# A two-layer adaptive-norm kernel on eight cores: new load order, fillers for TensorE, and expert 0's down product in float32

## The chip, the cores and the metric

One Trainium2 chip, all 8 cores; cores 0 to 3 are one die, 4 to 7 the other. The metric is the device time of the slowest core in microseconds, the median over runs of the same program. There are no transfers between cores: each core computes its own tokens.

## The reference

The input x has 2 sequences of 1024 tokens with 256 features, cond has one row of 256 per sequence. Two layers, cut to what is computed:

```
# layer 0: a gated recurrence over time, conditioned, then 14 experts, two per token
z = sigmoid(x_t @ W_z + h @ U_z + cond @ C_z + b_z)
r = sigmoid(x_t @ W_r + h @ U_r + cond @ C_r + b_r)
c = tanh(x_t @ W + (r * h) @ U + cond @ C + b)
h = (1 - z) * h + z * c
logits = h @ gate_w.T;  w = weights of the two best of softmax(logits)
moe = sum over the two of w * (gelu(h @ w1[e] + b1[e]) @ w2[e] + b2[e])
x = x + clip(h + moe, -100, 100)
# layer 1: mix with the condition, then a feed-forward with integer-rounded weights and values
y = mix(x, cond)
x = x + bitlinear(silu(bitlinear(y, w_gate)) * bitlinear(y, w_up), w_down)
```

A bitlinear rounds its weights to -1, 0, 1 times their mean magnitude, and its input to 8-bit integers by each row's largest magnitude.

## The kernel before, in words

Four cores share a sequence. Each core runs the whole recurrence over 1024 tokens (shifted by its place), in 4 blocks of 256, and keeps every fourth token for the experts: 256 tokens in two halves of 128. The engines are programmed one by one; the order on each is written out by hand, and semaphores tie them together.

**Load.** SyncE (line 270) asks for seven pieces of `head`, 512 KB each but the last (256 KB), cut by `CUTS` (line 89): conditioning weights of u and r; W_z and x block 0; conditioning weights of z and W; U_z and U; W_r and x block 1; x blocks 2 and 3; U_r. ScalarE's queue loads `small` (condition, biases, a mask; line 740). Then come seven small loads (lines 271 to 277) and the weights of experts 0 to 4 (line 279). VectorE multiplies the conditioning weights by the condition (`condition`, lines 1065 and 1067), TensorE sums them over partitions (line 432), VectorE adds biases (line 1040), and ScalarE forms guesses of the state from them (lines 745, 747); `guessed` (line 446) multiplies the guesses by U_z and U in float32. ScalarE makes the float16 upper parts of weights and x (`high_w` line 750, `high_x` line 754), VectorE the lower parts (`low_w` line 1056, `low_x` line 1031). The first product per gate is line 350, as nearly all matmuls of the recurrence.

**Rough passes.** The 4 blocks are done once from the guesses and then twice more in float16 (`rough_r`, `rough_z`, `rough_u`); a block is gates on ScalarE, a product and a scan (line 1114) on VectorE, products on TensorE.

**Exact passes.** A loop body computes three passes E, D and F: E anew, D and F as changes on top of sums that stay in PSUM. `project` adds W times x in three float16 parts, `exact` and `add` the recurrent terms; ScalarE reads the sums at line 813. At the end a verdict (`flag_sums`, `flag_products`, `verdict`, line 1332) decides if the body runs again; the body also holds the projections that a next body would need, and `unread` matmuls whose results nobody reads (line 425). Each engine leaves the loop after loading the written limit (lines 256 to 258). ScalarE and VectorE also split the matrices of experts 0 and 1 in the body (`early_split` line 843, `early_low` line 1302), and of expert 0's second matrix the lower part only behind the loop (`low_after(1)`, line 1302).

**Experts.** For each expert `up` (line 620) makes 24 matmuls from float16 upper and lower parts of weights and states, ScalarE applies gelu (line 946) and makes the upper part of the result (line 951), VectorE the lower (`hidden_low`, line 1444), `down` (lines 635 and 640) multiplies by the second matrix in three float16 terms, and `accumulate` (lines 1514, 1519) adds it with the token's gate. The matrices of experts to come are split by ScalarE (`high`, line 938) and VectorE (`low`, line 1448). The gates of the tokens come from `logits` (line 489) by a chain on VectorE (lines 1465 to 1486) with one step on ScalarE (line 958). The last expert's down product is float32 without a split (`last_down`, line 653). The layer-1 weights are rounded in between (`rounded` line 1505, `sign` line 966).

**Tail.** Mix (line 699), row maxima (line 1553), integers, transposes (line 709), gate and up products of 16 matmuls with 512 columns (line 716), silu (line 998), products (line 1575), row maxima (line 1581), rounding (lines 1009, 1603, 1589), transposes (line 724), copies (lines 1003, 1610), down product (line 733) and output (line 1614), in two halves of 128 tokens.

## Time and profile before

| what | us |
|---|---|
| median of 3 runs | 213.88 |
| lowest, highest | 213.45, 215.59 |
| the profiled execution | 214.05 |
| its longest span (core 5) | 212.5 |
| busy on core 5: TensorE, VectorE, ScalarE, GpSimd | 173.2, 170.1, 152.4, 9.4 |

The span runs from a core's first to its last instruction; the time includes some 1.5 us around it. PE is TensorE's matmuls, PEld its weight loads, DVE VectorE, ACT ScalarE, POOL GpSimd, SP SyncE. A row of the timeline gives start, duration, engine, line, operation, operands, count, and in brackets the idle time before it with what ended it. The granted clock is 1.00 at TensorE's full rate and 0.50 at half.

### The profile page before, as it was taken

What the parts mean: (1) busy time and instruction counts of PE and PEld (TensorE: products, weight loads), DVE (VectorE), ACT (ScalarE), POOL (GpSimd) and SP (SyncE); (2) the same over time, 40 slices, a digit from 0 to 9 for tenths busy, and PEclk for the clock granted to TensorE, in tenths of its full rate; (3) what the DMA queues carried; (4) which work ended last, traced back from release to release, by engine and by line L of the source; (5) the groups of instructions that cost most, each with busy time, mean ns of one, the idle gap of its engine ahead of it and who ended that gap; (6) DMA issues with size and microseconds to landing.
All of it is one profiled execution on the core that took longest, in us unless ns stands there. A gap on an engine that the chain in (4) does not pass through costs nothing.

```text
span 212.5 us, 4388 instructions; the slowest of 8 cores (208.5 to 212.5 us)
## 1 busy us (share of the span) xinstructions
PE 173.2 (82%) x1345; PEld 136.3 (64%) x1345; DVE 170.1 (80%) x317; ACT 152.4 (72%) x288; POOL 9.4 (4%) x24
## 2 busy tenths in 40 slices
PE   0257897996997779687689999999999999984654
PEld 0236674664886568443568779888888888861232
DVE  0352989899968899999877976999999999574682
ACT  2033887887687787857969876899988799953451
POOL 5000000000000000000000430030000000000000
PEclk9999999999999999999999999999999999998875
DMA  4999994000087000000007989445100000000001
GB/s 108 273 297 299 336 332 174 0 3 2 0 270 325 0 2 3 2 0 3 0 0 250 333 250 341 154 182 197 82 6 0 3 0 0 3 0 0 0 2 49
DMA packets 4801, 22.74 MB, mean 107 GB/s; under 512 B 926, under 2 KB 1324, under 8 KB 2604
## 3 DMA queue, kind: packets, MB, share of 16 engines
q1 hardware_dynamic: 4636, 22.47, 32.0%
q8 instruction: 11, 0.18, 0.3%
q14 instruction: 10, 0.08, 0.1%
q10 hardware_dynamic: 144, 0.01, 0.0%
HBM read 22.21 MB, written 0.26 MB: 106 GB/s over the span
## 4 chain that ended last, share of the span: by engine, by line
PE 61%; DVE 14%; issue 10%; ACT 9%; DMA 3%; DVEq 1%; PEld 0%; ACTq 0%; PEldq 0%
PE bank L350 18%; PE bank L620 17%; PE bank L635 10%; PE bank L640 5%; ACT room L813 4%; DMA small<-in_small 3%; PE bank L345 2%; PE bank L446 2%; DVE room L1239 1%; PE bank L432 1%; PE bank L716 1%; PE bank L425 1%; DVE room L1581 1%; DVE room L1269 1%; PE bank L733 1%
## 5 line engine op out<-in xcount | busy, mean ns | idle before, releaser
L350 PE MATMUL bank<-parts 128*128 128x256 f16 x216 | 30.2, 295 | 5.0 <-ACT parts L754 2.4
L620 PE MATMUL bank<-hT_hi,w_split_sb 128*128 128x256 f16 x224 | 33.6, 273 | 0.2 <-ACT room L951 0.2
L813 ACT ACTIVATE room<-bank,vb_act 128x256 f32<-128x256 f32 x64 | 25.8, 478 | 8.8 <-PE bank L350 8.5
L350 PEld LDWEIGHTS bank<-parts 128*128 128x128 f16 x216 | 22.3, 106 | 9.6 <-issue 5.5
L946 ACT ACTIVATE room<-bank,b_sb 128x256 f32<-128x256 f32 x56 | 23.1, 464 | 6.5 <-PE bank L620 6.5
L635 PE MATMUL bank<-w_split_sb,room 128*128 128x256 f16 x208 | 24.8, 272 | 0.0
L620 PEld LDWEIGHTS bank<-hT_hi,w_split_sb 128*128 128x128 f16 x224 | 21.9, 98 | 3.0 <-issue 0.5
L635 PEld LDWEIGHTS bank<-w_split_sb,room 128*128 128x128 f16 x208 | 20.1, 98 | 3.0 <-issue 0.5
L620 PE MATMUL bank<-hT_lo,w_split_sb 128*128 128x256 f16 x112 | 21.4, 273 | 0.0
L1448 DVE SCALAR_TENSOR_TENSOR w_split_sb<-main,w_split_sb 128x1024 f16<-128x1024 f32 x16 | 19.1, 1217 | 0.9 <-ACT w_split_sb L938 0.9
L1444 DVE TENSOR_TENSOR room<-room 128x1024 f16<-128x1024 f32 x13 | 16.1, 1240 | 3.3 <-ACT room L951 2.8
L951 ACT ACTIVATE room<-room 128x512 f16<-128x512 f32 x26 | 16.4, 630 | 2.4
L350 PE MATMUL bank<-state,parts 128*128 128x256 f16 x128 | 17.9, 272 | 0.0
L938 ACT ACTIVATE w_split_sb<-main 128x1024 f16<-128x1024 f32 x16 | 16.3, 1041 | 0.0
L1114 DVE TENSOR_TENSOR_SCAN state<-rough_room 128x515 f16<-128x515 f16 x12 | 14.7, 1226 | 0.4 <-issue 0.3
L350 PEld LDWEIGHTS bank<-state,parts 128*128 128x128 f16 x128 | 12.4, 98 | 3.2
L350 PE MATMUL bank<-pre_room,parts 128*128 128x256 f16 x80 | 11.5, 271 | 3.0 <-DVE pre_room L1229 2.4
L640 PE MATMUL bank<-w_split_sb,room 128*128 128x256 f16 x104 | 13.5, 273 | 0.3 <-DVE room L1444 0.3
L1519 DVE SCALAR_TENSOR_TENSOR room<-bank,room 128x256 f32<-128x256 f32 x26 | 11.4, 475 | 2.2 <-PE bank L640 2.2
L620 PEld LDWEIGHTS bank<-hT_lo,w_split_sb 128*128 128x128 f16 x112 | 11.0, 98 | 1.3
L350 PEld LDWEIGHTS bank<-pre_room,parts 128*128 128x128 f16 x80 | 7.3, 96 | 6.7 <-issue 5.1
L640 PEld LDWEIGHTS bank<-w_split_sb,room 128*128 128x128 f16 x104 | 10.1, 98 | 1.7 <-issue 0.5
(191 smaller groups left out, 302.2 us busy)
## 6 DMA issues: line engine op xcount, KB each, us to landing
main<-in_w SPq DMA_DIRECT2D x10, 1024.0 KB, 11.9
head<-in_w SPq DMA_DIRECT2D x4, 1024.0 KB, 7.9
head<-in_first SPq DMA_DIRECT2D x6, 512.0 KB, 10.5
pre_room<-in_wgT SPq DMA_DIRECT2D x1, 1024.0 KB, 6.9
pre_room<-in_wuT SPq DMA_DIRECT2D x1, 1024.0 KB, 10.6
pre_room<-in_wdT SPq DMA_DIRECT2D x1, 1024.0 KB, 12.6
head<-in_first SPq DMA_DIRECT2D x1, 256.0 KB, 11.9
x_res<-in_x_res SPq DMA_DIRECT2D x1, 256.0 KB
```

What stands on the lines that cost most here:

```text
L350: last = mm(half_of(bank, m), weights[:, gt, k, m * P:(m + 1) * P], values[:, k], start=(first and k + m == 0), stop=True, skip_group_chec ...
L620: last = mm(p_up[e % 2][half][:, f % 2 * TOK:(f % 2 + 1) * TOK], w1_part(e, part)[:, k, f * P:(f + 1) * P], states[:, k], start=(i + k == ...
L635: mm(p_dn(e, t), hid_hi[:, e % 2, f, t * P:(t + 1) * P], w2_part(e, part)[:, f], start=(t + part + f == 0), stop=False, skip_group_check=True)
L640: last = mm(p_dn(e, t), hid_lo[:, e % 2, f, t * P:(t + 1) * P], w2_part(e, 0)[:, f], start=False, stop=(f == KF - 1), skip_group_check=True)
L813: last = A(values[:, SCANS[f"{p}{b}"] % 4, m], half_of(held(gt, b), m), func, bias=bias[:, gt * KD + m:gt * KD + m + 1], scale=scale)
L938: A(w_part(e, which, 0), w_raw(e, which), ACT.Copy, scale=W_SCALE).then_inc(s["hi_made"], 1)
L946: A(hid[e % 2][:, f], p_up[e % 2][half][:, f % 2 * TOK:(f % 2 + 1) * TOK], ACT.Gelu, bias=b1_sb[:, e, f:f + 1], scale=1.0 / PRE_SCALE).the ...
L951: A(hid_hi[:, e % 2, 2 * half:2 * half + 2], hid[e % 2][:, 2 * half:2 * half + 2], ACT.Copy).then_inc(s["hid32_made"], 1)
L1114: V.tensor_tensor_scan(flat(state16[:, n % NBL])[:, 0:SPAN], flat(keep16[:, n % 3])[:, 0:SPAN], flat(taken16[:, n % 2])[:, 0:SPAN], 0.0, A ...
L1444: V.tensor_tensor(hid_lo[:, e % 2], hid[e % 2], hid_hi[:, e % 2], ALU.subtract).then_inc(s["hid_made"], 1)
L1448: V.scalar_tensor_tensor(out=w_part(e, which, 1), in0=w_raw(e, which), scalar=W_SCALE, in1=w_part(e, which, 0), op0=ALU.mult, op1=ALU.subt ...
L1519: V.scalar_tensor_tensor(out=acc[:, t], in0=p_dn(e, t), scalar=(gate_dn if e < NE - 1 else gate)[:, t, e:e + 1], in1=acc[:, t], op0=ALU.mu ...
```

## The change

- The seven pieces are cut anew. The first now holds all three gates' conditioning weights and what `small` held (774 KB; the separate load goes); then W_z and x block 0; U_z and W; U (256 KB); W_r and x block 1; U_r and x block 2; x block 3 (256 KB).
- ScalarE makes the upper parts of W_z and x block 0 before the guesses; VectorE does all three conditionings and biases first, and the lower parts of W_z and x block 0 around the two `cold` steps. TensorE sums the third gate's conditioning right behind the others. The guesses are bfloat16, and `guessed` reads the upper 16 bits of the float32 U as bfloat16.
- Two of three parts of `project(R_, 0)` come before the last `rough_u`, the third behind it, instead of at the head of the loop body; at the body's end `project(Z_, 0)` moves ahead of the last u change, `project(R_, 0)` is new there, and the 6 unread matmuls go. VectorE's flag steps move around the last take.
- Expert 0's down product is float32 from the unsplit matrix, as the last one's (`WHOLE`): its early split, late lower part, upper and lower hidden parts go. The logits of half 1 come between up(0) and up(1). `up` waits for the gelu of two experts before instead of the hidden upper part. The loads of experts 8 and 9 wait for expert 0's down product instead of hidden part 2.
- The last rounding of weights comes before the twelfth accumulation. In the tail 6 unread matmuls of 512 columns stand before the transposes, and 9 between the up products and the second transposes, in three groups with waits. The second half's maximum is taken before the first half's integers.

```diff
@@ names and cuts
-SPLITS = numbered("1 0 2 3")
+SPLITS = numbered("0 2 3")
+WHOLE = (0, NE - 1)
-        head = sb("head", [P, KD * T + 9 * KD * D])
-        CUTS = ((0, 1024), (1024, 2048), (2048, 3072), (4608, 5632), (3072, 4096), (5632, 6656), (4096, 4608))
+        head = sb("head", [P, KD * T + 9 * KD * D + 16])
+        CUTS = ((4608, 6144 + 4 * KD + EDGE), (0, 1024), (2048, 3072), (3072, 3584), (3584, 4608), (1024, 2048), (6160, 6672))
...
-        guess, guess_r, guess_rh = (sb(name, [P, KD]) for name in ("guess", "guess_r", "guess_rh"))
+        guess, guess_rh = (sb(name, [P, KD], BF16) for name in ("guess", "guess_rh"))
+        guess_r = sb("guess_r", [P, KD])
...
-        wx_in, cw_in, x_in, u_in = {Z_: 1, U_: 2, R_: 4}, {U_: 0, R_: 0, Z_: 2}, (1, 4, 5, 5), {Z_: 3, U_: 3, R_: 6}
+        wx_in, x_in, u_in = {Z_: 1, U_: 2, R_: 4}, (1, 4, 5, 6), {Z_: 2, U_: 3, R_: 5}
@@ SyncE
-            sp.wait_ge(s["hid_made"], 2)
+            sp.wait_ge(s["late_low"], 1)
+            sp.wait_ge(s["dn_made"], NT)
@@ TensorE
-                        last = mm(p_guess[gt][:, m:m + 1], uw[:, gt, k, m * P:(m + 1) * P], ...
+                        last = mm(p_guess[gt][:, m:m + 1], uw_bf[:, gt, k, m * P:(m + 1) * P], ...
...
             condition(R_)
+            condition(Z_)
...
-                    if n == 0 and gt == Z_:
-                        condition(Z_)
-                    if n == 0 and gt == U_:
-                        guessed(Z_)
-                        guessed(U_)
+                    if n == 0 and gt != R_:
+                        guessed(gt)
...
+            pe.wait_ge(s["rg_s"], FIRST - NBL - 1)
+            pe.wait_ge(s["w_lo_made"], 3)
+            project(R_, 0, (0, 1))
             rough_u(FIRST - 1)
...
+            project(R_, 0, (2,))
             no_take()
...
-                project(R_, 0)
                 exact(R_, 0)
...
                 add("F", Z_, 3)
+                pe.wait_ge(s["gates_made"], READ["RF3"])
+                project(Z_, 0)
+                no_take()
                 add("F", U_, 3)
...
                 logits(0)
-                project(Z_, 0)
-                no_take()
+                pe.wait_ge(s["gates_made"], READ["UF2"])
+                project(R_, 0)
...
                 project(U_, 0)
-                unread(6)
...
-            def last_down():
+            def whole_down(e):
...
-            logits(1).then_inc(s["logits_made"], 1)
             pe.wait_ge(s["hT_low"], 1)
             up(0, 0)
             up(0, 1)
+            logits(1).then_inc(s["logits_made"], 1)
             up(1, 0)
             up(1, 1)
...
+            def unread_wide(bank, count):
+                values = w_part(NE - 2, 1, 0)[:, 0:512]
+                for _ in range(count):
+                    mm(bank[:], w1_part(NE - 2, 0)[:, 0, 0:P], values, start=True, stop=True, skip_group_check=True)
+            unread_wide(banks[5], 3)
+            pe.wait_ge(s["x_chain"], NT + 2)
+            unread_wide(banks[5], 3)
...
+            pe.wait_ge(s["sg_made"], 2)
+            unread_wide(banks[2], 4)
+            pe.wait_ge(s["h_chain"], 1)
+            unread_wide(banks[2], 2)
+            pe.wait_ge(s["h_chain"], 3)
+            unread_wide(banks[2], 3)
@@ ScalarE
-            act.dma_start(small[:], a["small"]).then_inc(s["ld_c"], 16)
...
+            high_w(Z_)
+            high_x(0)
             act.wait_ge(s["vb_chain"], 1)
             A(guess[:], vb[:, U_ * KD:(U_ + 1) * KD], ACT.Tanh).then_inc(s["guess_made"], 1)
...
-            high_w(Z_)
-            high_x(0)
             high_w(U_)
...
-                early_split(1)
                 early_split(0)
...
-                    if e == NE - 1:
+                    if e in WHOLE:
                         continue
@@ VectorE
             condition(1, R_)
+            condition(2, Z_)
             bias(0, U_)
             bias(1, R_)
+            bias(2, Z_)
...
-            low_w(0, Z_)
-            low_x(0)
-            condition(2, Z_)
-            bias(2, Z_)
...
             cold(0, Z_)
+            low_w(0, Z_)
             cold(1, U_)
+            low_x(0)
...
                 scan("F", 2)
+                flag_sums()
                 take("F", 3)
-                flag_sums()
+                flag_products()
                 edge32("F", 3)
-                flag_products()
...
-            low_after(1).then_inc(s["late_low"], 1)
...
-            hidden_low(0)
             low(2, 0)
...
+                if e == 12:
+                    rounded(2, 0)
+                    rounded(2, 1)
                 accumulate(e)
...
             product(0, 1)
+            largest(0)
             steps(0)
             product(1, 0)
             product(1, 1)
+            largest(1)
```

## Rows read from the trace of the kernel before

**Rows 1.** Spans and mean granted TensorE clock of the cores.

```profile
core 3: 208.5 us, clock 0.974
...
core 5: 212.5 us, clock 0.974
```

**Rows 2.** The page's chain that ended last, shares by engine.

```profile
PE 61%; DVE 14%; issue 10%; ACT 9%; DMA 3%; DVEq 1%; PEld 0%; ACTq 0%; PEldq 0%
```

**Rows 3.** Timeline of core 5, load stage: start, duration, instruction, idle before it.

```profile
8.19 0.35 DVE L1065 TENSOR_SCALAR cond_rows<-head,small 128x256 f32<-128x256 f32 x1 [6.78 <-DMA small<-in_small]
...
9.28 1.84 PE L432 MATMUL bank<-ones,cond_rows 128*128 128x1 f32 x8 [9.28 <-DVE cond_rows L1067]
...
12.97 1.01 PE L350 MATMUL bank<-parts 128*128 128x256 f16 x4 [1.85 <-ACT parts L754]
...
18.04 1.84 PE L446 MATMUL bank<-guess_rh,head 128*128 128x1 f32 x8
...
20.30 0.84 ACT L770 ACTIVATE room<-bank,vb_cand 128x256 f16<-128x256 f32 x2 [0.86 <-DVE vb_cand L1052]
...
21.80 8.57 PE L350 MATMUL bank<-parts 128*128 128x256 f16 x52 [1.91 <-ACT parts L750]
```

**Rows 4.** Line 270, time to landing: pieces one to three, then three and four.

```profile
DMA to landing us min/median/max: 6.8/9.1/9.9
...
DMA to landing us min/median/max: 9.9/10.6/11.3
```

**Rows 5.** Timeline of core 5, last rough product and first exact block.

```profile
50.94 0.38 PE L345 MATMUL bank<-pre_room,ident_in 128*128 128x512 f16 x1 [0.95 <-DVE pre_room L1163]
...
52.54 1.47 PE L350 MATMUL bank<-parts 128*128 128x256 f16 x12 [0.76 <-PEq L508]
...
54.98 0.84 ACT L813 ACTIVATE room<-bank,vb 128x256 f16<-128x256 f32 x2 [0.64 <-PE bank L350]
...
61.17 0.69 DVE L1239 SCALAR_TENSOR_TENSOR room<-room 128x512 f32<-128x512 f32 x1 [0.89 <-ACT room L813]
```

**Rows 6.** Timeline of core 5, end of the exact passes and first experts.

```profile
103.55 0.60 PE L350 MATMUL bank<-pre_room 128*128 128x256 bf16 x4 [1.80 <-DVE pre_room L1232]
...
106.63 0.22 DVE L1332 SCALAR_TENSOR_TENSOR far<-far,moved 128x1 f32<-128x1 f32 x1
...
109.73 0.51 PE L489 MATMUL bank<-gwT,hT_all 128*128 128x14 f32 x4
...
110.42 1.23 DVE L1302 SCALAR_TENSOR_TENSOR w_split_sb<-main,w_split_sb 128x1024 f16<-128x1024 f32 x1 [1.11 <-DVEq L258]
...
118.75 0.60 PE L620 MATMUL bank<-hT_hi,w_split_sb 128*128 128x256 f16 x4 [0.21 <-ACT room L951]
```

**Rows 7.** The chain in order of time, 98 to 126: start, duration, what.

```profile
110.25 3.95 PE bank L620 x36
```

**Rows 8.** Core 5 by stretch: PE, PEld, DVE, ACT, POOL busy (count), clock, DMA, GB/s.

```profile
125.00:187.00 62.00, 61.91 (x547) 54.03 (x545) 56.16 (x69) 53.95 (x91) 2.06 (x4) 1.00 0.28 95
191.30:194.70 3.40, 0.99 (x7) 0.37 (x5) 2.38 (x10) 0.86 (x3) 0.00 (x0) 1.00 0.00 0
194.70:198.10 3.40, 3.12 (x8) 1.20 (x9) 0.75 (x1) 1.40 (x4) 0.00 (x0) 0.50 0.00 0
198.10:201.50 3.40, 2.02 (x10) 0.69 (x7) 2.33 (x5) 1.76 (x3) 0.00 (x0) 1.00 0.00 0
204.90:212.50 7.60, 4.10 (x23) 2.31 (x20) 2.90 (x9) 1.42 (x3) 0.00 (x0) 0.50 0.10 35
```

**Rows 9.** Timeline of core 5, last down product and tail.

```profile
185.36 3.62 PE L653 MATMUL bank<-head,room 128*128 128x256 f32 x16
...
199.51 1.22 DVE L1581 TENSOR_REDUCE room<-main 128x1 f32<-128x1024 f32 x1
...
203.35 0.78 PE L724 MATMUL bank<-ident_bf,main 128*128 128x128 bf16 x8 [3.23 <-DVE main L1589]
...
205.35 0.81 ACT L1009 ACTIVATE main<-main,round_up,room 128x512 f32<-128x512 f32 x1 [0.44 <-DVE room L1585]
```

More of the change, by code:

```diff
@@ L116, in build @@
         w2_part = lambda e, part: w_part(e, 1, part).rearrange("p (k c) -> p k c", k=KF)
-        small = sb("small", [P, KD + 3 * KD + EDGE])
+        small = cut(head, 12 * KD * D, KD + 3 * KD + EDGE)
         cond_col, bias_sb = cut(small, 0, KD), cut(small, KD, 3 * KD)
@@ L445, in guessed @@
                     for k in range(KD):
-                        last = mm(p_guess[gt][:, m:m + 1], uw[:, gt, k, m * P:(m + 1) * P], (guess if gt == Z_ else guess_rh)[:, k:k + 1],
+                        last = mm(p_guess[gt][:, m:m + 1], uw_bf[:, gt, k, m * P:(m + 1) * P], (guess if gt == Z_ else guess_rh)[:, k:k + 1],
                                   start=(k == 0), stop=(k == KD - 1), skip_group_check=True)
@@ L613, in up @@
                 if e > 1:
-                    pe.wait_ge(s["hid32_made"], 2 * (e - 2) + half + 1)
-                for f in (2 * half, 2 * half + 1):
-                    for i, (part, states) in enumerate(((0, hT_hi), (1, hT_hi), (0, hT_lo))):
-                        if (e, f, i) == (0, 0, 2):
-                            pe.wait_ge(s["hT_low"], NT + 1)
-                        for k in range(KD):
-                            last = mm(p_up[e % 2][half][:, f % 2 * TOK:(f % 2 + 1) * TOK], w1_part(e, part)[:, k, f * P:(f + 1) * P],
-                                      states[:, k], start=(i + k == 0), stop=(i == 2 and k == KD - 1), skip_group_check=True)
+                    pe.wait_ge(s["gelu_made"], KF * (e - 2) + 2 * half + 2)
+                columns = (2 * half, 2 * half + 1)
+                terms = ((0, hT_hi), (1, hT_hi), (0, hT_lo))
+                in_turn = [(f, i) for f in columns for i in range(3)]
+                if (e, half) == (0, 0):
+                    in_turn = [(f, i) for f in columns for i in range(2)] + [(f, 2) for f in columns]
+                for f, i in in_turn:
+                    part, states = terms[i]
+                    if (e, f, i) == (0, 0, 2):
+                        pe.wait_ge(s["hT_low"], NT + 1)
+                    for k in range(KD):
+                        last = mm(p_up[e % 2][half][:, f % 2 * TOK:(f % 2 + 1) * TOK], w1_part(e, part)[:, k, f * P:(f + 1) * P],
+                                  states[:, k], start=(f % 2 + i + k == 0), stop=(i == 2 and k == KD - 1), skip_group_check=True)
                 last.then_inc(s["up_made"], 1)
@@ L679, in _ @@
             for e in range(NE):
-                if e == NE - 1:
-                    last_down()
-                    break
-                down(e)
+                if e in WHOLE:
+                    whole_down(e)
+                else:
+                    down(e)
                 if e == 8:
@@ L757, in _ @@
             high_x(0)
+            act.wait_ge(s["vb_chain"], 1)
+            A(guess[:], vb[:, U_ * KD:(U_ + 1) * KD], ACT.Tanh).then_inc(s["guess_made"], 1)
+            act.wait_ge(s["vb_chain"], 2)
+            A(guess_r[:], vb[:, R_ * KD:(R_ + 1) * KD], ACT.Sigmoid).then_inc(s["guess_made"], 1)
             high_w(U_)
@@ L1546, in _ @@
                     rounded((e - 8) // 2, e % 2)
-                if e == 12:
-                    rounded(2, 0)
-                    rounded(2, 1)
             for t in range(NT):
```

63 lines of the change are left out of this document (29 added, 34 removed).

## The prediction

> **What bounds the kernel now.** I read the spans of the cores first, then the chain that ended last, then the timeline of the slowest core, stage by stage. The cores span 208.5 to 212.5 us and core 5 is the longest [rows 1]; all times below are its own. By the chain, 61% of the span is TensorE, 14% VectorE, 10% issue, 9% ScalarE [rows 2]. That average hides four different stages.
>
> In the load stage (0 to 32 us) nothing is full. VectorE starts the conditioning rows at 8.19, TensorE sums two gates from 9.28 to 11.12, the first product waits until 12.97, the second guess product (float32) runs from 18.04 to 19.88, the first tanh starts at 20.30, and the third gate's product at 21.80 starts the stream of matmuls [rows 3]. It is a chain of latencies behind the first landed piece. The rough and exact passes (32 to 110) are a chain over three engines with short waits. The experts are full: TensorE is busy 61.91 of 62.00 us [rows 8]. The tail is a chain again, and there TensorE's clock fell to half [rows 8].
>
> **Load phase.** The first piece grows from 512 to 774 KB: it takes in the third gate's conditioning weights and what the small DMA on ScalarE's queue brought. The first three pieces (512 KB each, issued 1.1, 1.5, 2.0) landed 6.8, 9.1 and 9.9 us after issue, so at 7.9, 10.6 and 11.9; the fourth, issued at 2.4, at 13.7 [rows 4]. Reading the new pieces off that curve by their summed bytes: the first (774 KB) at 9.3, the second (1286 KB) at 11.3, the third (1798 KB) at 12.8, the fourth (2054 KB) at 13.7. The bounds of the first are 8.6 (the extra 262 KB at the pace of the third piece, 512 KB in 1.3 us) and 10.6 (it needs all that two pieces needed).
>
> Conditioning then starts near 9.4 instead of 8.2. Before, TensorE followed it by 1.1 us and took 0.92 us a gate [rows 3]; now three gates run from 10.5 to 13.3. ScalarE splits the first weights and states before the guesses (11.4 to 12.6), so the product for z starts at 13.3 and takes 1.0 as before [rows 3]. The guessed product followed at 1.84 us in float32; as four narrow bfloat16 matmuls no row shows it. The nearest rows are the 0.11 us of a wide float16 matmul [rows 7], so 0.45, and the 1.84 as it was. I take 0.45: the 1.84 is 8 recorded passes for 4 float32 matmuls [rows 3], and sixteen-bit operands take one each. So: z product to 14.3, guess to 14.75, u product to 15.75, guess to 16.2; the tanh starts about 0.4 later at 16.6, as it did before (19.88 to 20.30), and the third product 1.5 after it, at 18.1 [rows 3]. Gain 3.7 us; with the outer bounds of both unknowns (landing -0.7 and +1.3, guesses twice 1.4) it is -0.4 to 4.4. VectorE now has two splits (0.7 each) in front of its first rough step; the stretch behind is paced by ScalarE, so I charge nothing; if that cover is gone, 0.5. Matmuls run at half speed early (1.01 us for 4 [rows 3], against 3.95 for 36 later [rows 7]); the stream of 52 speeds up in its own time, which can move the sum by 0.4 either way.
>
> The Trainium skill, "DMA: Bandwidth & Descriptors", section "How a descriptor splits into AXI transactions", says that a descriptor that doesn't start on a 256-byte boundary also fetches the unused bytes ahead of it. The new rows of 6188 bytes start off such a boundary, the old rows of 4096 did not. By it the first piece moves about 4% more, an estimate of 0.1 us on the landing. No row of before has such a piece.
>
> **First exact product moved up.** TensorE idled 0.95 us before the last rough product, waiting for VectorE (50.94) [rows 5]. Two of three parts of the r projection (eight matmuls, 0.9) go into that hole, the third behind it, so of the 1.47 us at 52.54 [rows 5] about 0.9 leaves the path and 0.45 stays ahead of the loop. ScalarE's early copy of expert 0's second matrix (1.0) goes too, else ScalarE would be late: it waited only 0.64 before the first gate at 54.98 [rows 5]. VectorE waited 0.89 for the candidate at 61.17 [rows 5], so an earlier gate passes straight on: gain 0.9, bounds 0 (VectorE's own queue holds) and 1.3.
>
> **End of the exact passes.** The z projection (12 matmuls, 1.4) and the padding go into TensorE's 1.80 us wait before the last u change at 103.55 [rows 6]; it just fits. The flag sums ahead of the last take bring the verdict (106.63) 0.1 earlier. The r projection and the u projection fill the rest up to the exit, six unread matmuls go. The exit itself waits for the written limit and its load, so TensorE can't start the experts before about 109.4, against 109.73 for the logits now [rows 6]. Gain 0.1; on cores whose clock fell here it may be more.
>
> **Expert 0.** Now up(0), up(1) are 48 matmuls at 0.11 (36 took 3.95 [rows 7]) = 5.3, the logits of token half 1 (0.5) sit in their middle, and the whole float32 down product is 16 recorded passes in 3.62, as the last expert's [rows 9]. 109.4 + 5.3 + 0.5 + 3.6 = 118.8. Before, the third expert's up started at 118.75 [rows 6]. The split version cost 24 matmuls, 2.6 us: float32 loses 1.0 there and the reordering gives 0.7 back. VectorE loses two steps of 1.23 (the late split at 110.42 and hidden_low(0)) but starts its gating chain 1.0 later, as the logits come later. Its split of the third expert's weights then ends near 118.3, just ahead of TensorE. Net 0, bounds -0.7 and +0.8. From there each expert is the same and TensorE is full, so the loads of experts 8 and 9, asked for some 2 us sooner, bring nothing; rounding ahead of the twelfth accumulation only brings the first half of the last result sooner (0.5), and the second half decides.
>
> **Tail.** Between 191.3 and 194.7 TensorE was busy 0.99 us, and then its clock was at 0.50, the 1.2 GHz level, for 194.7 to 198.1: 8 wide matmuls took 3.12 there, the rest of the sixteen 2.02 in the next stretch at 1.00, the 2.4 GHz level [rows 8]. So 0.43 against 0.22 each. The path to the first maximum (199.51) runs through six of them and the silu behind: 6 x 0.21 = 1.3. Six unread wide matmuls (0.22 each) now fill two holes ahead, 1.3 us of work in a stretch that had 0.99. They sit in waits for VectorE and delay nothing. If the clock holds, gain 1.3, else 0.
>
> The last part is less kind. The second token half's maximum (1.22 [rows 9]) now goes ahead of the first half's rounding. So the first transposes start 1.3 later than 203.35, ScalarE copies them later, and its rounding of the second half (205.35) is 0.9 later [rows 9]. About 0.4 returns, as the last eight matmuls no longer stand so close. So +0.5 with the clock low as now (0.50 from 204.9 on, with 4.10 us busy in 7.6 [rows 8]); if the nine new unread ones hold it up, eight last matmuls and the transposes save 1.1, so -0.6. There are still 2.5 us without TensorE work after the nine; now the idle before the fall was 3.23 [rows 9]. I take +0.2.
>
> **Sum.** -3.7 - 0.9 - 0.1 + 0 - 1.3 + 0.2 = -5.8. The profiled execution took 214.05 (its span 212.5 and 1.5 around it): 208.25. The median of the three runs is 0.17 lower, so I predict 208.1.
>
> **Rivals.** (A) The load gain comes out at half: the first piece lands with the old second one (10.6) and the narrow products take 0.7 each instead of 0.45. For it: the first 8 us moved bytes unevenly, and every step hangs on this landing; against: the pieces that follow came 1.3 to 1.8 us apart. Gain 1.9 instead of 3.7: 209.9.
>
> (B) The clock falls in the tail all the same. For it: the fillers cover 1.3 of some 2.4 idle us; against: at 198.1 to 201.5, with 2.02 us busy, the clock stayed for the next stretch [rows 8]. It costs the 1.3 and the 0.3 between +0.2 and +0.5: 209.7. The Trainium skill, "TensorE: Matmul & The Clock Gate", section "Part 4: PE-mode transpose", says that transposes don't count as busy in the way matmuls do. By it the transposes of the last stage hold nothing up, and the last stage goes at half clock: that alone is +0.3, 208.4. The trace agrees so far, the clock being low over the last transposes.
>
> (C) The slowest core loses more in its waits than I see and gets it all back, for instance a TensorE exit at 108.8 and full clock to the end: 208.1 - 0.6 - 0.8 = 206.7.
>
> (D) Slower: a second body of the exact passes. The guesses are rounded to bfloat16, so the rough passes start elsewhere; if the verdict's test of the last change fails on one core, that core runs the body again, from 52.5 to 109.7, 57 us [rows 5, 6]: 265. It decides at the threshold of that test. Against it: two rough rounds and three exact passes lie between. The profile doesn't show the margin.
>
> (E) The change does nothing where I count it: the float32 expert and the later logits cost the 0.8 of their bound, the first product's 0.9 is eaten by VectorE, and (A) and (B) hold: 208.1 + 0.8 + 0.9 + 1.8 + 1.6 = 213.2, the same within 1%.
>
> **Chances.** Forecast 0.60, (A) 0.14, (B) 0.12, (C) 0.08, (D) 0.03, (E) 0.03. One per cent (2.1 us) is about what a measurement of this kernel can tell. All but (D) and (E) are faster by more than that; (A) and (B) together come to 211.5, close to the bound, so I move 0.02: faster 0.92, same 0.05, slower 0.03. The range goes from 205.9 (C and a little load gain more) to 210.6 (A with part of B).
>
> **What would show it.** Right: first conditioning row near 9.4, stream of matmuls from about 18, first gate of the loop 0.9 closer to the last rough product, the third expert's up 8.6 to 9.4 after the loop's exit, clock at 1.00 for all sixteen wide matmuls. Wrong: a first row after 10.5; a VectorE or ScalarE wait that has taken the place of the 0.89; two bodies; TensorE waiting for VectorE's split before the third expert; a clock of 0.50 at the sixteen.

## The result, and the profile after

The changed kernel takes 206.85 us, the median, against 213.55 for the kernel before in the same comparison; the ratio is 0.967, with the interval 0.961 to 0.973. The forecast was 208.1 with a range of 205.9 to 210.6. Executions in which one die ran at a lower clock (of the changed kernel those of 216.46 and 226.73 us) are in the medians, but not in the ratios and not in the mean spans below. In the profiled execution (206.57 us) core 3 is the longest, no longer core 5 [rows 1]. Spans and mean granted clock of the changed kernel's cores:

```profile
core 3: 204.8 us, clock 0.975
...
core 5: 202.8 us, clock 0.992
```

The longest span changes its core from one execution to the next, so the gain is read stage by stage. The table takes eight landmarks from each core's timeline (first conditioning row; third gate's product; first take of the exact passes; written limit; third expert's up; last down product; first maximum; end of span). The first two columns are the slowest core of each profiled execution, the others the mean of all eight cores of one.

```
us from landmark to landmark     core 5   core 3   mean of eight cores
                                 before   after    before  load alone  after
start -> first conditioning row    8.19     7.42     6.36     6.61      6.81
-> third gate's product           13.61     7.68    13.62     7.85      7.89
-> first take of the exact passes 39.37    38.00    39.13    38.80     37.68
-> written limit                  46.85    47.40    47.23    46.87     47.16
-> third expert's up              10.73    10.76    10.87    10.92     10.76
-> last down product              66.61    66.63    66.62    66.62     66.62
-> first maximum                  14.15    12.89    14.17    14.16     12.89
-> end                            13.00    14.02    12.39    12.48     13.01
end                              212.51   204.80   210.40   204.30    202.83
```

Two of the eight stages carry the gain: 5.7 us up to the third product and 1.3 in the tail. The passes give 1.45 more ahead of the first take; the first row comes 0.45 later, and the last stage gives 0.6 back, 1.0 between the two slowest cores. The load stage first, core 5 again, as in [rows 3]; timeline of the changed kernel:

```profile
7.34 0.35 DVE L1088 TENSOR_SCALAR cond_rows<-head 128x256 f32<-128x256 f32 x1 [5.93 <-DMA head<-in_first]
...
8.43 2.69 PE L437 MATMUL bank<-ones,cond_rows 128*128 128x1 f32 x12 [8.43 <-DVE cond_rows L1090]
...
10.99 1.01 PE L355 MATMUL bank<-parts 128*128 128x256 f16 x4
...
11.88 0.25 PE L451 MATMUL bank<-guess,head 128*128 128x1 bf16 x4
...
12.01 1.01 PE L355 MATMUL bank<-parts 128*128 128x256 f16 x4
...
12.82 0.29 PE L451 MATMUL bank<-guess_rh,head 128*128 128x1 bf16 x4
...
13.52 0.84 ACT L795 ACTIVATE room<-bank,vb_cand 128x256 f16<-128x256 f32 x2
...
15.02 7.50 PE L355 MATMUL bank<-parts 128*128 128x256 f16 x52 [1.92 <-ACT parts L771]
```

The two guessed products are 0.25 and 0.29 us, and the u product starts 0.13 after the first of them. Before, the second took 1.84 [rows 3]. From the first row to the stream of 52 matmuls it is 7.68 instead of 13.61.

The front of the exact passes, to be read against [rows 5] (last rough product, third part of the projection, first gate, first take):

```profile
43.62 0.38 PE L350 MATMUL bank<-pre_room,ident_in 128*128 128x512 f16 x1
...
44.27 0.60 PE L355 MATMUL bank<-parts 128*128 128x256 f16 x4
...
46.38 0.84 ACT L838 ACTIVATE room<-bank,vb 128x256 f16<-128x256 f32 x2 [0.31 <-PE bank L355]
...
52.58 0.69 DVE L1262 SCALAR_TENSOR_TENSOR room<-room 128x512 f32<-128x512 f32 x1 [0.72 <-ACT room L838]
```

From the last rough product to the first gate it is 2.76 us, where it was 54.98 - 50.94 = 4.04, and to the first take 8.96 instead of 10.23. Further on, the exit of the passes, answering to [rows 6]:

```profile
99.32 0.25 DVE L1359 TENSOR_SCALAR limit<-bank 1x1 int32<-1x1 f32 x3
...
100.72 0.78 PEld L632 LDWEIGHTS bank<-hT_hi,w_split_sb 128*128 128x128 f16 x8 [1.10 <-issue]
100.75 1.03 PE L632 MATMUL bank<-hT_hi,w_split_sb 128*128 128x256 f16 x8 [0.85 <-DVE hT_lo L1448]
...
106.35 3.62 PE L665 MATMUL bank<-main,room 128*128 128x256 f32 x16
```

The whole float32 down product of expert 0 takes 3.62, as the last one did [rows 9], and the third expert's up follows 10.76 us after the limit; it was 10.73.

The tail by stretch on core 3, to be read against [rows 8] (PE, PEld, DVE, ACT, POOL busy with counts, clock, DMA share, GB/s), and two stretches of its exact passes:

```profile
79.00:82.40 3.40, 1.42 (x11) 0.78 (x9) 3.16 (x5) 3.31 (x10) 0.00 (x0) 1.00 0.00 0
82.40:86.00 3.60, 3.60 (x17) 2.14 (x16) 2.96 (x8) 2.23 (x6) 0.00 (x0) 0.53 0.00 0
187.50:191.00 3.50, 3.49 (x17) 1.61 (x18) 1.72 (x3) 2.41 (x5) 0.00 (x0) 1.00 0.00 0
191.00:194.00 3.00, 2.33 (x10) 0.61 (x8) 2.73 (x5) 1.86 (x3) 0.00 (x0) 1.00 0.01 3
194.00:198.00 4.00, 1.84 (x13) 1.39 (x14) 3.14 (x8) 1.72 (x4) 0.00 (x0) 0.64 0.00 0
198.00:203.00 5.00, 3.69 (x21) 2.39 (x19) 1.73 (x4) 0.81 (x2) 0.00 (x0) 0.61 0.08 26
```

The sixteen wide matmuls (187.5 on) now run at 1.00, the 2.4 GHz level. The clock falls behind them, over the last products, and it also fell once inside the exact passes, at 82.4, behind a stretch with 1.42 us of TensorE work. The fall in the exact passes is new on the slowest core and costs it 0.55 us (47.40 against 46.85). And the last part, against [rows 9]:

```profile
190.78 1.22 DVE L1601 TENSOR_REDUCE room<-main 128x1 f32<-128x1024 f32 x1
...
192.11 0.15 DVE L1606 TENSOR_SCALAR room<-room 128x1 f32<-128x1 f32 x1
...
194.05 1.22 DVE L1601 TENSOR_REDUCE room<-main 128x1 f32<-128x1024 f32 x1
...
195.75 1.01 PE L751 MATMUL bank<-ident_bf,main 128*128 128x128 bf16 x8 [2.26 <-DVE main L1612]
...
197.17 1.87 PE L760 MATMUL bank<-parts,main 128*128 128x256 bf16 x8 [0.41 <-ACT main L1027]
```

The second maximum stands ahead of the transposes, which start 4.97 us after the first maximum; it was 3.84.

### The profile page after: what moved, and what is told of

It reads as the page before. It is cut to its first block, busy times and chain, and to the rows that moved or that the text cites. A ratio compares the mean times of both kernels' runs of the same rounds, so it can differ in the third digit from the quotient of the medians.

```text
span 204.8 us, 4393 instructions; the slowest of 8 cores (201.3 to 204.8 us)
## 1 busy us (share of the span) xinstructions
PE 174.5 (85%) x1350; PEld 136.8 (67%) x1350; DVE 167.3 (82%) x315; ACT 150.7 (74%) x285; POOL 9.4 (5%) x24
## 4 chain that ended last, share of the span: by engine, by line
PE 67%; DVE 11%; issue 9%; ACT 8%; DMA 3%; DVEq 1%; ACTq 0%
PE bank L355 20%; PE bank L632 18%; PE bank L647 10%; PE bank L652 5%; ACT room L838 3%; PE bank L665 3%; DMA head<-in_first 3%; PE bank L350 3%; PE bank L760 2%; PE bank L430 2%; PE bank L437 1%; DVE room L1292 1%; DVE room L1262 1%; ACT rough_room L789 1%; DVE pre_room L1237 1%
## 5 line engine op out<-in xcount | busy, mean ns | idle before, releaser
L355 PE MATMUL bank<-parts 128*128 128x256 f16 x228 | 32.0, 295 | 2.5 <-ACT parts L771 1.9
L355 PEld LDWEIGHTS bank<-parts 128*128 128x128 f16 x228 | 23.5, 106 | 7.4 <-issue 3.0
L647 PE MATMUL bank<-w_split_sb,room 128*128 128x256 f16 x192 | 22.9, 272 | 0.0
L647 PEld LDWEIGHTS bank<-w_split_sb,room 128*128 128x128 f16 x192 | 18.5, 98 | 2.7 <-issue 0.4
L1467 DVE TENSOR_TENSOR room<-room 128x1024 f16<-128x1024 f32 x12 | 14.8, 1231 | 3.2 <-ACT room L975 3.0
L975 ACT ACTIVATE room<-room 128x512 f16<-128x512 f32 x24 | 15.1, 630 | 2.2
L355 PE MATMUL bank<-pre_room,parts 128*128 128x256 f16 x80 | 12.6, 294 | 2.2 <-DVE pre_room L1252 1.7
L652 PE MATMUL bank<-w_split_sb,room 128*128 128x256 f16 x96 | 12.4, 273 | 0.0
L355 PEld LDWEIGHTS bank<-pre_room,parts 128*128 128x128 f16 x80 | 8.0, 104 | 6.3 <-issue 4.1
L1292 DVE TENSOR_TENSOR_SCAN room<-room 128x515 f32<-128x515 f32 x8 | 9.8, 1226 | 1.0 <-DVE room L1262 0.5
```

The lines of the kernel that those rows point to most:

```text
L355: last = mm(half_of(bank, m), weights[:, gt, k, m * P:(m + 1) * P], values[:, k], start=(first and k + m == 0), stop=True, skip_group_chec ...
L647: mm(p_dn(e, t), hid_hi[:, e % 2, f, t * P:(t + 1) * P], w2_part(e, part)[:, f], start=(t + part + f == 0), stop=False, skip_group_check=True)
L652: last = mm(p_dn(e, t), hid_lo[:, e % 2, f, t * P:(t + 1) * P], w2_part(e, 0)[:, f], start=False, stop=(f == KF - 1), skip_group_check=True)
L975: A(hid_hi[:, e % 2, 2 * half:2 * half + 2], hid[e % 2][:, 2 * half:2 * half + 2], ACT.Copy).then_inc(s["hid32_made"], 1)
L1292: scan_ = V.tensor_tensor_scan(flat(state(p, b))[:, 0:SPAN], flat(keep[:, n % 4])[:, 0:SPAN], flat(taken[:, n % 3])[:, 0:SPAN], 0.0, ALU.m ...
L1467: V.tensor_tensor(hid_lo[:, e % 2], hid[e % 2], hid_hi[:, e % 2], ALU.subtract).then_inc(s["hid_made"], 1)
```

## The experiments

Times are medians; "ratio" is to the kernel before, with its interval. "Mean core" is the mean of the eight cores, of their spans over a kernel's timed runs, or of a stretch in its profiled execution; by chance it moves less than the slowest core. The mean span is 203.0 for the changed kernel. Experiments 2, 3, 4 and 8 were measured in one comparison, in which the kernel before took 215.05 us (213.37 to 217.39), 1.0 to 1.5 more than in the others. Their ratios count as unclear, so I compare these four with the changed kernel, by times and spans.

**1. The load phase alone.** The kernel before with the new cuts, the new order on the engines and the bfloat16 guesses, and nothing else:

```diff
-                        last = mm(p_guess[gt][:, m:m + 1], uw[:, gt, ...
+                        last = mm(p_guess[gt][:, m:m + 1], uw_bf[:, gt, ...
             condition(U_)
             condition(R_)
+            condition(Z_)
```

> The kernel before with the new load phase alone. Theory (a chain of latencies behind the first piece, shortened once and for all): from the first conditioning row to the stream of matmuls 7.7 us instead of 13.6, the stages behind it unchanged, time about 5.5 us under before, ratio near 0.975. Rival (the shift is partly given back, as the later stages wait for weights or clock): the same 7.7 at the front, but some later stage longer, and 3 us or less under before.

Measured: 208.46 us, ratio 0.976 (0.973 to 0.979). The kernel before took 213.88 in this comparison. So the load phase is 5.4 us of the 7.0 between 213.88 and the changed kernel's 206.85, and I had put it at 3.7. The column "load alone" above says where: 5.8 from the first row to the third product, less 0.25 on the first row itself, and nothing given back later.

**2. The guesses in float32 again**, in the new order:

```diff
-                        last = mm(p_guess[gt][:, m:m + 1], uw_bf[:, gt, ...
+                        last = mm(p_guess[gt][:, m:m + 1], uw[:, gt, ...
```

> The changed kernel with the two guessed products in float32 again (weights read as float32, guess in float32); the load order and the places of the products stay. Theory (the guessed product for z lies between the z product and the u product on TensorE, the one for u ahead of the guessed tanh, both on the chain to the stream of matmuls): each took 0.24 to 0.29 us in bfloat16 and 1.84 in float32, so the stream starts 1.6 us later if the z guess is hidden behind the wait for the u weights and 3.1 later if it is not: 208.5 to 210.0 us, ratio 0.975 to 0.982. Rival (the guesses were hidden and the load's gain is its order alone): the stream starts within 0.5 us of 7.7 after the first conditioning row, 206.9 to 207.4.

Measured: 208.74 us, ratio 0.973 (0.965 to 0.981). Timeline of core 5 of this variant:

```profile
10.10 1.01 PE L355 MATMUL bank<-parts 128*128 128x256 f16 x4
...
10.99 1.84 PE L451 MATMUL bank<-guess,head 128*128 128x1 f32 x8
...
12.69 1.01 PE L355 MATMUL bank<-parts 128*128 128x256 f16 x4
...
13.50 1.71 PE L451 MATMUL bank<-guess_rh,head 128*128 128x1 f32 x8
```

Both lie on the chain: the u product waits for the first, the tanh for the second. The third product comes 10.76 us after the first row on the mean core, against 7.89. So 2.9 of the 5.7 us of this stage are the type of two tiny products. The other 2.8 are what is left: the place of the products, the order on the engines and the new pieces together, which weren't tried one by one. The mean core is 2.5 us longer, the slowest 1.9.

**3. A bigger first piece.** Another 256 KB (x block 1) moved into it, 1030 KB in all:

```diff
-        CUTS = ((4608, 6144 + 4 * KD + EDGE), ... (3584, 4608), ...
+        CUTS = ((4096, 6144 + 4 * KD + EDGE), ... (3584, 4096), ...
```

> The changed kernel with the second block of states (256 KB) moved from the fifth piece into the first, which grows from 774 to 1036 KB; nothing else moves. Theory of the forecast (a piece lands by its summed bytes, 512 KB in 1.3 us at the best pace of the timeline before): first conditioning row 0.65 to 1.3 us later than in the changed kernel on the mean core, 7.5 to 8.1 instead of 6.8, and the time 0.6 to 1.3 us longer, 207.5 to 208.2. Rival (the first landing hangs on a fixed latency, not on bytes: 262 KB more brought 0.45 us in the change): row 0.2 to 0.5 us later, 207.0 to 207.3.

Measured: 207.87 us, ratio 0.968 (0.960 to 0.976). The first row comes at 7.84 on the mean core, 1.03 later than in the changed kernel, and the mean span over the timed runs is 0.7 longer. So the forecast's pace, bytes that cost 0.65 to 1.3 us for some 260 KB, holds for this step. For the step that the change made the first row seems to say less: 0.25 (load alone, 6.61 against 6.36) to 0.45 (after, 6.81). But in the kernel before, the row waited for two loads [rows 3]. Both were issued at 1.1; size and time to landing on core 5:

```profile
head<-in_first SPq DMA_DIRECT2D x1, 512.0 KB, 6.8
small<-in_small ACTq DMA_DIRECT2D x1, 5.5 KB, 7.0
```

The small load landed 0.2 us behind the piece on all eight cores, and so held the first row back on each. The pieces themselves landed, on the mean core, at 6.00 before, 6.50 in the load phase alone and 6.71 in the changed kernel: 0.5 to 0.7 us for the 262 KB, near the lower end of the forecast's pace. The row followed the landing by 0.36 before and by 0.10 after, so dropping the small load gave about 0.26 back.

**4. The three edits around the exact passes undone.**

```diff
-            project(R_, 0, (0, 1))
             rough_u(FIRST - 1)
...
+                project(R_, 0)
                 exact(R_, 0)
...
-                pe.wait_ge(s["gates_made"], READ["RF3"])
-                project(Z_, 0)
-                no_take()
                 add("F", U_, 3)
```

> The changed kernel with three of its edits undone: the r projection of the first exact product stands at the head of the exact passes again, ahead of it nothing, the z and r projections of the last steps stand at their old places, and the flag sums follow the last take. Theory (the projection fills a wait of TensorE and leaves the path): from the first rough step to the first take of the exact passes +0.9 to +1.2 us on every core, 52.0 to 53.1 on the mean core, and the slowest core 0.9 to 1.4 us longer than in the changed kernel, 207.8 to 208.3 (ratio to before 0.972 to 0.974). If the clock of TensorE falls again in the last exact pass (before it stood at 0.50 for 102 to 108 us in six of eight cores, in the changed kernel nowhere), it was the moved projections that held it up, and the exit comes another 0.3 to 0.5 later. Rival (VectorE's own queue holds that stretch, so the first exact product was free): same as the changed kernel within 0.3 us, 206.9.

Measured: 208.82 us, ratio 0.973 (0.967 to 0.979), 1.97 longer than the changed kernel; its mean core is 2.2 longer. From VectorE's step ahead of the last rough product to the first gate it is 4.59 us on every core, where the changed kernel has 3.42: 1.17 us. The rest, 1.2 on the mean core, is at the exit. Timeline of core 7 of this variant, its slowest:

```profile
97.05 0.66 PE L355 MATMUL bank<-pre_room 128*128 128x256 bf16 x4 [1.81 <-DVE pre_room L1251]
...
99.07 2.72 PE L355 MATMUL bank<-parts 128*128 128x256 f16 x12
...
101.88 2.64 PE L355 MATMUL bank<-parts 128*128 128x256 f16 x12
...
105.65 1.04 PE L628 MATMUL bank<-hT_hi,w_split_sb 128*128 128x256 f16 x8
```

TensorE waits 1.81 us for VectorE; behind that the two projections take 2.72 and 2.64 where 1.47 is usual [rows 5], and the experts start 3.60 us after the limit. On the cores whose clock held it was 1.72, in the changed kernel 1.44 on all eight. In the kernel before six of eight cores showed the clock at 0.50 between the last u change and the exit, in the changed kernel none. What I had booked as 0.1 is worth about 1.2 here (11.97 against 10.76 from the limit to the third expert). On the three cores whose clock held it is 11.04, so 0.28 is the order itself and the rest the clock. The three edits were undone together, so that it was the z projection in the 1.81 that held the clock is likely, not shown.

That the kernel before had the same falls and still reached the third expert after 10.87 is a matter of expert 0. With its split product TensorE waits for VectorE before the third expert, if it comes early. Core 0 of experiment 1, whose clock held:

```profile
110.65 1.03 PE L640 MATMUL bank<-w_split_sb,room 128*128 128x256 f16 x8 [0.45 <-DVE room L1441]
```

There four cores start the experts 1.7 us after the limit and four 2.5 to 2.6, and the third expert comes after 10.92 on all eight. With the float32 product there is nothing left to hide in: from the first matmul of the experts to the third expert's up it is 9.32 to 9.33 us on all eight cores, in this variant and in the changed kernel, and a later exit is paid in full. Experiment 5 has the fourth case, and with it the two edits can be told apart.

**5. Expert 0 as before,** split, with its lower parts:

```diff
-WHOLE = (0, NE - 1)
...
-                if e in WHOLE:
-                    whole_down(e)
+                if e == NE - 1:
+                    last_down()
+                    break
```

> The changed kernel with expert 0 as before: split down product, early split and late lower part, logits of half 1 ahead of up(0). Theory of the prediction (net 0): from the written limit to the third expert's up 10.7 to 10.8 us, as in both kernels, time the same as the changed kernel within 0.3 us. Rival (the float32 product is what lets VectorE keep up): that stretch 11.5 us, time 0.8 us longer.

Measured: 206.48 us, ratio 0.966 (0.964 to 0.969). From the limit to the third expert's up it is 10.92 on the mean core, against 10.76. TensorE starts the experts 1.33 us after the limit and then waits 0.76 for VectorE's lower part of expert 0 (0.67 on one core). So what float32 costs TensorE comes back as a wait for VectorE that goes. And with the split product the new exit brings nothing, 10.92 here and 10.92 in experiment 1 with the old one, while with float32 it is 10.76 against 11.97. Float32 alone, with the old exit, would have cost 1.05 us. The time is 0.4 us less than the changed kernel's and the mean core 0.4 more (203.4), so neither is ahead.

**6. Without the fifteen unread wide matmuls.**

```diff
-            unread_wide(banks[5], 3)
-            pe.wait_ge(s["x_chain"], NT + 2)
-            unread_wide(banks[5], 3)
...
-            unread_wide(banks[2], 4)
```

> The changed kernel without the 15 unread wide matmuls of the tail. Theory (they hold TensorE's clock): granted clock 0.50 in part of the sixteen wide matmuls on most cores, last down product to first maximum 14.1 us instead of 12.9, time 1.3 us longer than the changed kernel. Rival (the clock holds by itself now that the tail starts at another moment): 12.9 and no change.

Measured: 206.92 us, ratio 0.968 (0.966 to 0.970). The time, then, shows nothing; the trace does. Core 1 of this variant by stretch, then its timeline:

```profile
183.00:186.50 3.50, 1.08 (x7) 0.45 (x5) 2.38 (x10) 0.82 (x2) 0.00 (x0) 0.96 0.00 0
186.50:190.00 3.50, 3.22 (x9) 1.22 (x10) 0.75 (x1) 1.50 (x4) 0.00 (x0) 0.55 0.00 0
```

```profile
186.78 5.01 PE L728 MATMUL bank<-parts,main 128*128 128x512 bf16 x16 [0.42 <-ACT main L1002]
```

The sixteen take 5.01 us here and 3.61 in the changed kernel. On the mean core the first maximum comes 13.98 us after the last down product, against 12.89, and the mean span is 204.1 against 203.0. By stages the six ahead are worth 1.1 us on the mean core and the nine behind 0.5 (13.50 against 13.01 in the last stage). Part of it doesn't reach the span: in the profiled execution of this variant fewer clock falls lay in the exact passes (46.90 on the mean core against 47.16), and the longest span was 204.8 in both kernels.

**7. The second maximum back** behind the first half's rounding:

```diff
             def steps(t):
                 one = slice(t, t + 1)
+                dve.wait_ge(s["hh_made"], 2 * t + 2)
+                V.tensor_reduce(h_max[:, one], sg[:, t], ...
...
             product(0, 1)
-            largest(0)
             steps(0)
             product(1, 0)
             product(1, 1)
-            largest(1)
```

> The changed kernel with the second half's maximum behind the first half's integers again. Theory (the new order delays ScalarE's rounding of the second half): first maximum to the last output row 9.6 us or less on the slowest core instead of 10.6 to 11.4, first transposes 3.8 after the maximum instead of 5.0, time 0.9 us shorter. Rival (the order is neutral, the clock decides): 10.4 and more on cores whose clock is at 0.50, time the same within 0.3.

Measured: 205.16 us, ratio 0.959 (0.956 to 0.962), better than the changed kernel. Timeline of core 5 of this variant, the last part:

```profile
192.20 1.52 ACT L1033 ACTIVATE main<-main,round_up,room 128x512 f32<-128x512 f32 x2 [1.14 <-DVE room L1606]
...
194.00 0.78 PE L751 MATMUL bank<-ident_bf,main 128*128 128x128 bf16 x8 [0.94 <-DVE main L1610]
...
194.17 1.21 DVE L1602 TENSOR_REDUCE room<-main 128x1 f32<-128x1024 f32 x1
...
195.23 1.09 PE L760 MATMUL bank<-parts,main 128*128 128x256 bf16 x8 [0.44 <-ACT main L1027]
...
198.40 1.03 PE L760 MATMUL bank<-parts,main 128*128 128x256 bf16 x8 [0.51 <-ACT main L1027]
```

TensorE now waits 0.94 us, not 2.26, and the two groups of eight last matmuls take 1.09 and 1.03; the first group took 1.87 on core 3 of the changed kernel. From the first maximum to the end it is 11.73 to 11.78 us on all eight cores, against 12.22 to 14.02. Even the cores of the changed kernel whose clock held (12.22) are 0.5 slower: that is the order itself, as I had put it. The rest comes with the idle time: with the new order the clock falls behind the 2.26 us, with the old one it holds behind the 0.94.

**8. The same without the nine late fillers.**

```diff
-            unread_wide(banks[2], 4)
-            pe.wait_ge(s["h_chain"], 1)
-            unread_wide(banks[2], 2)
-            pe.wait_ge(s["h_chain"], 3)
-            unread_wide(banks[2], 3)
```

> The changed kernel with the second maximum back behind the first half's rounding (205.16 us with all fillers) and without the nine unread matmuls behind the sixteen wide ones; the six ahead of them stay. Theory (the nine hold the clock at 2.4 GHz over the last products): first maximum to end 11.75 us with them on every core, 12.2 to 13.0 without, as in the kernel before, so 205.6 to 206.4. Rival (the order alone brought the 1.7 us, the nine nothing): 11.75 stays, 205.2.

Measured: 205.16 us, ratio 0.955 (0.948 to 0.963). The last part takes 11.73 to 12.73 by core, 12.20 on the mean one: the nine hold the clock, for 0.45 us of the mean core (its mean span is 202.1 against 201.7), but that is below what the time shows.

**9 to 11. A filled hole in the exact passes,** beside the variant of 7 and the changed kernel, in one comparison. In the variant of 7 the clock had fallen at this hole on five of the eight cores (the expectation says six) and on a sixth at an earlier one:

```diff
                 add("D", R_, 2)
+                pe.wait_ge(s["gates_made"], READ["UF1"])
+                unread(5, held(U_, 1))
                 pe.wait_ge(s["last_taken"], ENDS["F1"])
                 unread(5)
```

> The variant with the second maximum back (205.16 us), and five more unread matmuls in the exact passes: TensorE stands idle there for 1.98 us until VectorE's take of F1, and six of eight cores show the clock at 0.50 in the stretch behind that idle time. The five write the bank of the candidate for block 1, which ScalarE has read by then, and take 0.22 us each, 1.1 in all, inside the 1.98. Theory (the idle time brings the fall, and the fall costs 0.65 to 1.6 us of the exact passes, which take 46.7 us from the first take to the written limit in the cores without it and 47.4 to 48.4 in the others): 46.7 to 47.0 on every core, the mean core 0.7 shorter and the slowest about 0.9: 204.0 to 204.6 us. Rival (the fall moves to the next idle time, or the five delay the matmuls behind them): stage at 47.4 or more in several cores still, 205.0 to 205.5.

> The variant with the second maximum back behind the first half's rounding, once more, beside the changed kernel on one chip and in more rounds. If its 1.7 us are its own: ratio to before 0.956 to 0.962 and 1.3 to 1.9 us below the changed kernel. Rival (half of it was the choice of runs): less than 0.9 us below.

> The changed kernel itself, as the measure for the two beside it: 206.5 to 207.2 us, ratio to before 0.965 to 0.970; from first maximum to end 12.2 to 14.0 us by core, and the clock at 0.50 for one stretch of the exact passes in about half of the cores.

Measured: hole filled 204.73 us, ratio 0.956 (0.953 to 0.959); second maximum back 205.17, 0.959 (0.956 to 0.962); changed kernel 206.76, 0.966 (0.963 to 0.969). By 7 and by this comparison the order of the second maximum is worth 1.6 us. The filled hole is a half miss. By stretch, core 0 of the variant of 7 behind its hole, then core 2 of the filled one at the earlier place, with its waits there:

```profile
77.30:80.70 3.40, 1.52 (x13) 0.91 (x10) 2.97 (x6) 3.40 (x10) 0.00 (x0) 1.00 0.00 0
80.70:84.10 3.40, 3.25 (x11) 1.55 (x12) 3.02 (x6) 1.23 (x4) 0.00 (x0) 0.50 0.00 0
```

```profile
63.80:67.20 3.40, 1.59 (x14) 1.00 (x12) 3.06 (x7) 2.87 (x7) 0.00 (x0) 1.00 0.00 0
67.20:70.60 3.40, 3.40 (x18) 2.35 (x17) 2.98 (x5) 2.51 (x5) 0.00 (x0) 0.50 0.01 2
```

```profile
63.55 0.60 PE L355 MATMUL bank<-pre_room 128*128 128x256 bf16 x4 [0.82 <-DVE pre_room L1311]
64.86 0.60 PE L355 MATMUL bank<-pre_room,parts 128*128 128x256 f16 x4 [0.71 <-DVE pre_room L1254]
...
67.00 0.86 PE L355 MATMUL bank<-pre_room 128*128 128x256 bf16 x4 [1.11 <-DVE pre_room L1257]
```

The fall at 80 is gone on all eight cores, and five of them run the exact passes in 46.72 to 46.75 us. The other three lose the clock earlier, at 67, behind waits of 0.82, 0.71 and 1.11 us close together, and pay 1.6 for it (48.35 to 48.39). The mean core is 0.55 shorter than in the variant of 7; in the time the intervals of the two overlap, so only the step from the changed kernel is shown. Filling the earlier waits too wasn't tried.

## Why the prediction was right or wrong

**The load phase** had the right mechanism and the wrong size: the term was -3.7 and measured -5.4. The chain was the one I wrote down (row, conditioning, z product, guess, u product, guess, tanh, third product), and from the tanh to the third product it took 1.5 us, as forecast. Two things in it were off. From the first row to the third product I had 8.7, and it took 7.68: about half of that 1.0 is the guesses, charged at 0.45 each, where the rows say 0.25 and 0.29 and the u product starts 0.13 behind the first; the rest is a z product 3.65 us after the row instead of 3.9, and a u product that takes 0.8 and not 1.0 of the chain. The other 0.75 is on the first row: I put it 1.2 us later (8.19 to 9.4), and on the mean core it moved by 0.25 to 0.45. I had the landing 1.4 later (7.9 to 9.3) and it moved by 0.5 to 0.7; the 0.26 between the two is the small load that went (experiment 3). The 1.4 came from the landing curve of core 5, whose first row was the latest of all eight (8.19; the mean was 6.36), and in the later executions other cores were the latest. The Trainium skill, "DMA: Bandwidth & Descriptors", "How a descriptor splits into AXI transactions", says that a descriptor off a 256-byte boundary also fetches the unused bytes ahead of it, and the forecast's estimate from that was 0.1 us. Its 4% is the most that a row of 6188 bytes can fetch in vain (252 bytes), and the mean over the rows about half of that, again an estimate. No run here can show it: eleven executions with this same first piece landed it at 6.47 to 6.72 us on the mean core.

**First exact product:** -0.9, measured -1.17 on every core, inside its bounds. The gate comes 1.28 sooner behind the last rough product, which itself starts 0.1 later behind the matmuls put ahead of it. The third part of the projection, which I had left on the path with 0.45, runs at 44.27, in the wait of TensorE's queue that was 0.76 before [rows 5] and is 0.35 now, so nearly all of the 1.47 left the path.

**End of the exact passes:** -0.1, and against the kernel before it measured about that (10.87 to 10.76, together with expert 0's edit). But undone alone it costs 1.2: the kernel before hid a late exit behind expert 0's wait for VectorE, and the float32 product took that cover away (experiments 4 and 5). "On cores whose clock fell here it may be more" was the clause that mattered; that it hangs on expert 0 the forecast didn't see.

**Expert 0:** 0, and it is -0.16 to the third expert's up and nothing in the time. TensorE starts the experts 1.44 us after the limit (forecast 109.4 - 108.0) and the third expert's up comes after 10.76 (forecast 118.8 - 108.0).

**The tail's clock:** -1.3, measured -1.28 on the mean core and -1.26 between the slowest. Here the first half of rival B fell: all sixteen wide matmuls ran at 1.00.

**The last part:** +0.2, measured +0.6 on the mean core and +1.0 between the slowest. This is the step that failed. The order cost its 0.5, but I then counted in part on the nine fillers to hold the clock up (+0.2, between +0.5 and -0.6). With the second maximum in front TensorE stands 2.26 us without work behind them. I had that idle time in the forecast, at 2.5, and weighed it too lightly: the clock fell on six of eight cores behind it. The gain of 0.6 was there only in the other order (12.39 before, 11.75 in experiment 7). The Trainium skill, "TensorE: Matmul & The Clock Gate", "Part 4: PE-mode transpose", says that transposes don't count as busy as matmuls do, and by it rival B had the last stage at half clock. The changed kernel agrees with that over its first group of last products (1.87 us on core 3). In experiment 7 the last products ran at full clock (1.09 and 1.03 us) with transposes ahead of each, so the result of that rule didn't show; whether transposes count, no run here tells.

**Not in the forecast:** the clock fall inside the exact passes, +0.55 on the slowest core. It had been in the kernel before too, on two of its eight cores, but not on core 5, the one that the forecast was read from. On the mean core it is no loss (47.16 against 47.23).

In sum the forecast was 5.8 us of gain, and the runs give about 7. The load phase gave 1.7 more than its term; the small gains and losses behind it nearly cancel. Rival A (half the load gain) was wrong in direction. C's 206.7 is nearest to the measured time, but not for its reasons: neither an exit at 108.8 on the old scale nor full clock to the end brought it. No core ran a second body (D), and VectorE did not eat the first product's gain (E).

## What to carry to other kernels

Where TensorE waits in a chain of engines, its clock is part of the price of a wait: what you put into the wait can be worth more than what it removes from elsewhere, and an edit that lengthens a wait can cost the clock over the stage behind it. Take a slow core's landing time from all cores, not from the one that ended last, and read a sum of stages on the mean core: the slowest of eight hid a gain of 1.1 us. What an edit is worth depends on the edits beside it: the new exit was worth nothing while the next stage had a wait that hid the late one (10.92 us both ways), and 1.2 us without that wait. Small products in float32 on a latency chain are worth a look at their type: two of them were 2.9 us here.

## What the runs showed of the hardware

The clock fell behind waits of TensorE in five places (waits of 1.8 to 3.2 us, and once 0.82, 0.71 and 1.11 close together), and whether it fell at one of them differed between cores that ran the same instructions: in the variant of 7 the exact passes took between 46.7 and 48.4 us by core. With the largest hole filled, three cores fell at one that had rarely shown before. And the first piece landed, on the mean core of eight that load at once, at 6.00 us with 512 KB, at 6.47 to 6.72 with 774 KB (eleven executions) and at 7.74 with 1030 KB, with up to 3.1 us between the earliest and the latest core of one execution. A load of 5.5 KB issued on the other queue at the same moment landed 0.2 us behind the 512 KB, on all eight cores.
